# A transformer stack on one core: nine norms moved into the stage before them, and a scan that repeats keys and queries by identity products

## What was changed

Nine of the norm stages are gone (all but the first, the one before the scan, the one before the first expert stage, and the one inside the scan's mixer). The stage in front of each makes a `NextNorm` and calls its pieces: statistics of four tiles as soon as they are added to X, the factors on GpSimd, the application to xn, the transposes and the store to xnT. The gate stage also runs VectorE's gate product one group ahead. In the scan, raw keys and queries of a batch are computed once, split into a high and a low float32r part, and repeated for each j by products with `pick`, columns of the identity; the loop over batches is written out, vT and gT exist once per batch, and the raw products of the second batch are made during steps 2 to 5 of the first. `sq`, `state` and `vk` lie in buffers of the experts. The fetch of the slot embeddings moves from the removed norm stage to the ffn stage behind it, and the slot embeddings' transposes use one PSUM bank in place of two.

```diff
+class NextNorm:
+
+
+
+    def __init__(self, C, S, X, xn, xnT, banks, again=None, columns=None):
+        self.C, self.X, self.xn, self.xnT, self.banks, self.again, self.columns = C, X, xn, xnT, banks, again, columns
+        self.stats, self.moments = S.sb("n_stats", [P, NT, 6]), S.sb("n_moments", [P, NT, 2])
+        self.spread, self.roots = S.sb("n_spread", [P, NCH, 2, TPC]), S.sb("n_roots", [P, NCH, 2, TPC])
+        self.factor = S.sb("n_factor", [P, NCH, TPC])
+        self.counted, self.measured, self.spread_ok = S.sem("n_counted"), S.sem("n_measured"), S.sem("n_spread_ok")
+        self.rooted, self.joined, self.scaled = S.sem("n_rooted"), S.sem("n_joined"), S.sem("n_scaled")
+        self.normed, self.turned, self.stored = S.sem("n_normed"), S.sem("n_turned"), S.sem("n_stored")
+
+    def count(self, dve, n):
+        ins = dve.bn_stats(self.stats[:, n, :], self.X[:, n, :])
+        if n % TPC == TPC - 1:
+            ins.then_inc(self.counted, 1)
+
+    def sum_up(self, dve, g):
+        dve.wait_ge(self.counted, g + 1)
+        for n in range(g * TPC, (g + 1) * TPC):
+            ins = dve.bn_aggr(self.moments[:, n, :], self.stats[:, n, :])
+        ins.then_inc(self.measured, 1)
+
+    def count_group(self, dve, g):
+        for n in range(g * TPC, (g + 1) * TPC):
+            self.count(dve, n)
+        self.sum_up(dve, g)
+
+    def factors(self, pool, g):
+        variance = self.moments[:, g * TPC:(g + 1) * TPC, 1]
+        pool.wait_ge(self.measured, g + 1)
+        if self.again == "rms":
+            pool.tensor_copy(self.spread[:, g, 0, :], variance).then_inc(self.spread_ok, 1)
+            pool.tensor_scalar(self.spread[:, g, 1, :], variance, LN_EPS, None, ALU.add).then_inc(self.spread_ok, 1)
+            pool.wait_ge(self.spread_ok, 2 * g + 2)
+            pool.tensor_tensor(self.roots[:, g, :, :].rearrange("p a t -> p (a t)"),
+                               self.spread[:, g, :, :].rearrange("p a t -> p (a t)"), self.C.half[:, 0:2 * TPC], ALU.pow
+                               ).then_inc(self.rooted, 1)
+        else:
+            grow, add = (1.0 + LN_EPS, LN_EPS * LN_EPS) if self.again == "layer" else (1.0, LN_EPS)
+            pool.tensor_scalar(self.spread[:, g, 0, :], variance, grow, add, ALU.mult, ALU.add).then_inc(self.spread_ok, 1)
+            pool.wait_ge(self.spread_ok, g + 1)
+            pool.tensor_tensor(self.factor[:, g, :], self.spread[:, g, 0, :], self.C.neg_half[:, 0:TPC], ALU.pow
+                               ).then_inc(self.scaled, 1)
+
+    def apply(self, dve, n):
+        g, k = n // TPC, n % TPC
+        if k == 0:
+            if self.again == "rms":
+                dve.wait_ge(self.rooted, g + 1)
+                dve.scalar_tensor_tensor(out=self.factor[:, g, :], in0=self.roots[:, g, 1, :], scalar=RMS_EPS,
+                                         in1=self.roots[:, g, 0, :], op0=ALU.mult, op1=ALU.add).then_inc(self.joined, 1)
+                dve.wait_ge(self.joined, g + 1)
+                dve.reciprocal(self.factor[:, g, :], self.factor[:, g, :]).then_inc(self.scaled, 1)
+            dve.wait_ge(self.scaled, g + 1)
+        ins = dve.tensor_scalar(self.xn[:, n, :], self.X[:, n, :], self.moments[:, n, 0:1], self.factor[:, g, k:k + 1],
+                                ALU.subtract, ALU.mult)
+        if k == TPC - 1:
+            ins.then_inc(self.normed, 1)
+
+    def apply_group(self, dve, g):
+        for n in range(g * TPC, (g + 1) * TPC):
+            self.apply(dve, n)
+
+    def turn(self, pe, g):
+        wait(pe, self.normed, g + 1)
+        wait(pe, self.stored, g + 1 - len(self.banks))
+        for k in range(TPC):
+            mm = pe.transpose(self.banks[g % len(self.banks)][:, k * P:(k + 1) * P], self.xn[:, g * TPC + k, :], self.C.ident[:, :])
+        mm.then_inc(self.turned, 1)
+
+    def store(self, act, g):
+        act.wait_ge(self.turned, g + 1)
+        at, bank = slice(g * CH, (g + 1) * CH), self.banks[g % len(self.banks)]
+        if self.columns is None:
+            act.copy(self.xnT[:, at], bank).then_inc(self.stored, 1)
+        else:
+            act.activation(self.xnT[:, at], bank, ACT.Identity, bias=self.columns[:, 1:2], scale=self.columns[:, 0:1]
+                           ).then_inc(self.stored, 1)
...
@@ -501,6 +585,10 @@
                         down_product(n - 2)
                     if aside is not None:
                         aside.tensor(pe, n)
+                    if n in (12, 16):
+                        norm.turn(pe, n // TPC - 3)
+                for g in (2, 3):
+                    norm.turn(pe, g)
...
@@ -572,9 +667,18 @@
                         split(n // TPC + 2)
                     if n % TPC == 2 and n > TPC:
                         add(n // TPC - 1)
+                    if n % TPC == 3 and n > TPC:
+                        wait(dve, added, n // TPC)
+                        norm.count_group(dve, n // TPC - 1)
+                    if n % TPC == 1 and n > 2 * TPC:
+                        norm.apply_group(dve, n // TPC - 2)
                     if aside is not None:
                         aside.vector(dve, n)
                 add(G - 1)
+                wait(dve, added, G)
+                norm.count_group(dve, G - 1)
+                for g in (G - 2, G - 1):
+                    norm.apply_group(dve, g)
...
-
-                @block.vector
-                def _(dve):
-                    dve.wait_ge(G.loaded, 16 * 9)
-                    for j in range(HD):
-                        for rep, w in ((krep_w, W["Wk"]), (qrep_w, W["Wq"])):
-                            dve.tensor_copy(rep[:, j, :].rearrange("p (h i) -> p h i", i=HD),
-                                            w[:, j:D:HD].unsqueeze(2).to_broadcast([P, H, HD]))
-
-            scan_over_tokens(nc, C, S, W, bf, krep_w, qrep_w, xnT, mixed)
+            scan_over_tokens(nc, C, S, G, E, W, bf, xnT, mixed)
         normalise(nc, C, "mix0_norm", mixed, mixed, gamma=gamma[:, :], beta=beta[:, :])
-        gate_and_project(nc, C, X, xnT, mixed, Wg, Wout)
-
...
+    EXTRA = {2: "v", 3: "f", 4: "k", 5: "q"}
+    pick = S.sb("pick", [P, HD, D], F32R)
+    vT = [S.sb(f"vT{b}", [P, SEQ]) for b in range(BATCH)]
+    gT = [S.sb(f"gT{b}", [P, SEQ]) for b in range(BATCH)]
+    kT = [[S.sb(f"kT{b}_{part}", [P, SEQ], F32R) for part in ("high", "low")] for b in range(BATCH)]
+    qT = [[S.sb(f"qT{b}_{part}", [P, SEQ], F32R) for part in ("high", "low")] for b in range(BATCH)]
+    scratch = ([E.W1T[:, e:e + 2, :].rearrange("p e f -> p (e f)") for e in range(0, NEXP, 2)]
+               + [E.W2T[:, e:e + 2, :, :].rearrange("p e m d -> p (e m d)") for e in range(0, NEXP, 2)])
+    sq, state = scratch[0:2], scratch[2]
+    vk = scratch[3]
     p_k = [S.ps(f"p_k{k}", [P, SEQ]) for k in range(2)]
     p_q = S.ps("p_q", [P, SEQ])
...
+    scanned, summed, out_stored = S.sem("scanned"), S.sem("summed"), S.sem("out_stored")
+    uses = [("k", 0), ("v", 0)]
+    for s in range(STEPS_OF):
+        uses.append(("K", s))
+        if s - 1 in EXTRA:
+            uses.append((EXTRA[s - 1], 1))
+    USE = {entry: k for k, entry in enumerate(uses)}
+    RAW = [("k", 0), ("v", 0), ("f", 0), ("q", 0)] + [(EXTRA[s], 1) for s in sorted(EXTRA)]
+
+    def bank_of(entry):
...
         @block.tensor
         def _(pe):
-            with pe.Fori(0, BATCH) as b:
-                def product(dst, w):
-                    for c in range(SEQ // CH):
-                        mm = pe.matmul(dst[:, c * CH:(c + 1) * CH], w, xnT[:, ds(b * SEQ + c * CH, CH)],
-                                       start=True, stop=True)
-                    return mm
-
-                def k_of(j):
-
-                    if j == 0:
-                        pe.wait_ge(v_stored, b + 1)
+            def free_bank(entry):
+                if USE[entry] >= 2:
...
-                product(p_k[0], W["Wv"][:, :]).then_inc(v_ready, 1)
-                product(p_q, W["Wf"][:, :]).then_inc(f_ready, 1)
-                k_of(0)
-                q_of(0)
-                for j in range(HD):
-                    if j + 1 < HD:
-                        k_of(j + 1)
-                        q_of(j + 1)
-                    if j == 0:
-                        pe.wait_ge(out_stored, b)
-                    pe.wait_ge(sq_done, b * HD + j + 1)
...
+                for c in range(SEQ // CH):
+                    mm = pe.matmul(bank_of(entry)[:, c * CH:(c + 1) * CH], W["W" + what][:, :],
+                                   xnT[:, b * SEQ + c * CH:b * SEQ + (c + 1) * CH], start=True, stop=True)
+                mm.then_inc(raw_ready, 1)
+
+            def repeat(dst, j, parts):
+                for c in range(SEQ // CH):
+                    for x in range(2):
+                        mm = pe.matmul(dst[:, c * CH:(c + 1) * CH], pick[:, j, :], parts[x][:, c * CH:(c + 1) * CH],
+                                       start=(x == 0), stop=(x == 1))
+                return mm
+
+            def k_of(s):
+                b, j = s // HD, s % HD
```

(163 more changed lines are left out.)

209 lines of the change are left out of this document (146 added, 63 removed).

## What the kernel has to compute

```python
x = x + 0.5 * _L0_ffn_ref(_layernorm(x), W1, b1, W2, b2)
x = x + _L0_attn_ref(_layernorm(x), Wq, Wk, Wv, Wf, bf, Wg, Wout, gamma, beta)
x = x + 0.5 * _L0_ffn_ref(_layernorm(x), ...)
x = x + 0.5 * _L1_ffn_ref(_layernorm(x), ...)      # 8 experts, each token goes to one
x = x + _L1_attn_ref(_layernorm(x), ...)           # two stacked causal attentions, projection
x = x + 0.5 * _L1_ffn_ref(_layernorm(x), ...)
x = x + 0.5 * _L2_ffn_ref(_layernorm(x), ...)      # ternary weights, rms norm inside
x = x + _L2_attn_ref(_layernorm(x), ...)           # 16 heads, ALiBi, its own norm inside
x = x + 0.5 * _L2_ffn_ref(_layernorm(x), ...)
x = x + 0.5 * _L3_ffn_ref(_layernorm(x), ...)      # soft mixture over 1024 slots
x = x + _L3_attn_ref(_layernorm(x), ...)           # resonant filter
x = x + 0.5 * _L3_ffn_ref(_layernorm(x), ...)

# inside _L0_attn_ref: q, k, v, fg are (tokens, 16 heads, 8), one step per token
def step(state, inp):
    qt, kt, vt, gt = inp
    state = state * gt[..., None] + vt[..., None] * kt[..., None, :]
    out_t = jnp.einsum('bhij,bhj->bhi', state, qt)
    return (state, out_t)
```

## Baseline

| | |
|---|---|
| time, median of 3 runs | 2395.14 us (2387.44 to 2395.66) |
| profiled execution, its own time | 2387.82 us |
| its span | 2386.0 us |
| mean granted clock of TensorE | 0.919 |
| TensorE busy (matmul) | 2032.1 us, 85% |
| VectorE busy | 1580.3 us, 66% |
| ScalarE busy | 1303.4 us, 55% |
| GpSimd busy | 476.7 us, 20% |

### Profiler output for the unedited kernel

The page is one execution under the profiler, slowest core; times in us unless marked ns, Lnnn a source line. Parts: engine busy times, 40 slices in busy tenths (PEclk is TensorE's granted clock), DMA queues, the critical chain, the costliest instruction groups (busy, mean ns, idle before and its releaser), DMA issues. The chain is left out here.

```text
span 2386.0 us, 38830 instructions
## 1 busy us (share of the span) xinstructions
PE 2032.1 (85%) x13821; PEld 1332.8 (56%) x13821; DVE 1580.3 (66%) x3142; ACT 1303.4 (55%) x2476; POOL 476.7 (20%) x507
## 2 busy tenths in 40 slices
PE   5785573799999983779999999999999977996998
PEld 3453371333333323755666666666666656885888
DVE  6775545888888832457777777777777766456545
ACT  4113342377777771446666666666666645442543
POOL 2001333222211213433222222222222212001000
PEclk8896786699999995879999999999999988997999
DMA  7000023011111101100000000000000013000000
GB/s 175 1 0 1 18 70 118 24 34 36 29 29 29 28 2 44 44 17 3 7 5 6 6 6 7 5 6 5 7 6 5 3 32 93 1 1 1 1 1 19
DMA packets 74056, 55.24 MB, mean 23 GB/s; under 512 B 24559, under 2 KB 65583, under 8 KB 73743
## 3 DMA queue, kind: packets, MB, share of 16 engines
q1 hardware_dynamic: 71374, 47.65, 7.5%
q0 software_dynamic: 2496, 5.13, 0.6%
HBM read 37.51 MB, written 13.93 MB: 22 GB/s over the span
## 5 line engine op out<-in xcount | busy, mean ns | idle before, releaser
L1940 DVE CUSTOM_DVE_ANT_0 mix_h_weights<-mix_h_p_s,mix_h_bias 128x1024 f32<-128x1024 f32 x256 | 312.9, 1222 | 230.3 <-PE mix_h_p_s L1777 180.1
L1473 ACT ACTIVATE mix_a_e<-mix_a_p_e 128x512 f32<-128x512 f32 (+3 forms) x768 | 328.2, 498 | 124.9 <-PE mix_a_p_e L1425 119.2
L1889 ACT ACTIVATE mix_h_weights<-mix_h_weights,mix_h_neg_max 128x1024 f32<-128x1024 f32 x256 | 294.7, 1151 | 89.2 <-DVE mix_h_neg_max L1940 88.8
L1777 PE MATMUL mix_h_p_s<-mix_h_k,mix_h_q 128*128 128x512 f32 x1024 | 331.9, 446 | 2.9 <-POOL mix_h_k L1727 2.9
L1501 DVE TENSOR_REDUCE mix_a_part_max<-mix_a_p_s 128x2 f32<-128x1024 f32 (+1 forms) x256 | 282.7, 1153 | 23.9 <-PE mix_a_p_s L1401 15.1
L1777 PEld LDWEIGHTS mix_h_p_s<-mix_h_k,mix_h_q 128*128 128x128 f32 x1024 | 180.2, 189 | 152.5 <-issue 129.4
L1788 PE MATMUL mix_h_p_t<-ident,mix_h_weights 128*128 128x128 f32 x2048 | 265.3, 272 | 0.0
L1788 PEld LDWEIGHTS mix_h_p_t<-ident,mix_h_weights 128*128 128x128 f32 x2048 | 239.4, 141 | 35.3 <-issue 0.8
L1805 PE MATMUL mix_h_p_y<-mix_h_turned,mix_h_V 128*64 128x512 f32 x1024 | 247.7, 605 | 0.0
L1881 ACT COPY mix_h_turned<-mix_h_p_t 128x512 f32<-128x512 f32 x256 | 150.0, 586 | 169.4 <-PE mix_h_p_t L1788 167.8
L1425 PE MATMUL mix_a_p_e<-mix_qs,mix_ks 50*128 50x512 bf16 (+3 forms) x768 | 186.1, 331 | 15.4 <-ACT mix_a_e L1473 10.7
(11 more groups left out here) (567 smaller groups left out, 3568.1 us busy)
## 6 DMA issues: line engine op xcount, KB each, us to landing
ffn_raw<-in_L_ffn_W_dram SPq DMA_DIRECT2D x8, 512.0 KB, 6.6
mix_qs<-mix_q SPq DMA_DIRECT2D x32, 96.0 KB
mix_ks<-mix_k SPq DMA_DIRECT2D x32, 96.0 KB
mix_qs<-mix_q SPq DMA_DIRECT2D x32, 64.0 KB
mix_ks<-mix_k SPq DMA_DIRECT2D x32, 64.0 KB
ffn_wo<-in_L_attn_Wo_dram SPq DMA_DIRECT2D x64, 32.0 KB, 2.0
ffn_wg<-in_L_ffn_Wg_dram SPq DMA_DIRECT2D x4, 512.0 KB, 7.7
ffn_wu<-in_L_ffn_Wu_dram SPq DMA_DIRECT2D x4, 512.0 KB, 7.2
```

Source lines behind the costliest of these rows:

```text
L1473: act.activation(e[:, (m * NG + n) % 3, j % 2 * 2 + j // 2, 0:w], p_e[at % 3][:, 0:w], ACT.Exp).then_inc(e_done, 1)
L1777: mm = pe.matmul(slot[:, keys], q1[u % 2][:, queries], k[u % 2][:, keys], start=(part == 0), stop=stop, skip_group_check=True)
L1889: act.activation(weights[g % 3][:, :], weights[g % 3][:, :], ACT.Exp, bias=neg_max[:, g % 4:g % 4 + 1], scale=-1.0, accum_out=sums[u % 2][ ...
L1940: dve.tensor_tensor_reduce(weights[g % 3][:, :], p_s[t % 2][:, :], bias[u % 2][:, at:at + SEQ], 1.0, 3.0e38, ALU.add, ALU.min, neg_max[:, ...
```

## Measured

Faster: a run takes 1.6% less time than it did.

| | before | after |
|---|---|---|
| time, median | 2391.29 us (4 runs, 2386.45 to 2395.66) | 2354.29 us (4 runs, 2351.11 to 2355.90) |
| span of the profiled execution | 2386.0 us | 2354.2 us |
| mean granted clock of TensorE | 0.919 | 0.925 |
| TensorE busy | 2032.1 us | 2012.2 us |
| VectorE busy | 1580.3 us | 1588.7 us |

The ratio is 0.9844 with a 95% interval of 0.9817 to 0.9871: 37 us faster (of 2391), between 31 and 44, which is 1.6%. The forecast was 2343 us, a gain of 52.

What follows compares the result with a forecast made beforehand. The kernel was taken as a chain of stages split by barriers, where a lone norm has nothing to hide under; 36, 8 and 13 us sum to 57, less about 5 gives 52, so 2343 us, range 2322 to 2364.

Steps and rivals of the forecast that it cites:

- the same time: Whole kernel: the outcome that the time stays the same, chance 0.04, beside 0.94 for faster and 0.02 for slower.
- A norm that hides leaves 4.8 us behind and gives back 6.6: Norm behind a stage with idle VectorE: only the last group trails, near 4.8 us of 11.4, returning some 6.6.
- the new order of the gates: Gate stage: the new order may add 3 us to the 6.6 us from its hidden norm.
- 36 us from five stages: Two linear ffn, soft output, 16-head attention and gate stages: 6.6 us each, plus 3 at the gate, 36 us.
- copies for TensorE that come late behind the norm's work: Whole kernel: norm work delays VectorE's copies for TensorE, taking about 5 us off the gain.
- 8 us from four stages with their additions in one burst: Resonant, two expert stages and projection: VectorE's work stays in series; with a barrier saved each, 8 us together.
- 13 us from the scan: Scan, paced by VectorE: two waits and the weights' repetition go, three differences come in, 13 us gained.
- both mechanisms: Scan: VectorE's waits for TensorE per step (5.5 us) and between the batches (8.2 us) both go.
- The separate repetition of weights: Scan: this separate work goes, giving 3 us.
- three differences: Scan: three differences of 1.22 us come in on VectorE, against the gain.
- The way to a slower kernel: TensorE's lost rests paid back in clock: 0.919 falling to 0.885 adds 78 us, giving 2421; chance 0.02.

Runs made afterwards that it cites:

- the first repair: The changed kernel with GpSimd's norm factors of group g-1 put ahead of the scale of group g in both linear ffn stages; 2353.93 us, ratio 0.9844.

## Afterwards

### Why the kernel got faster as forecast, by 37 us and not by 52

The kernel went from 2391.3 to 2354.3 us, 37 us faster (31 to 44). The forecast was 2343 us, and 52 us of gain. The time lies inside the forecast range of 2322 to 2364. The chances were less apt: if a gain must be above 2% to be called faster, a gain of 1.6% counts as the same time, which had been given 0.04, though the upper end of the range was itself only 1.3% below the time before.

**The main cause.** Two thirds of the gain come from the moved norms: with the nine norms moved and the old scan the kernel took 0.9896 of its time before (25 us less), with the new scan alone 0.9958 (10 us less), and with both 0.9844. A norm that had stood as a stage of its own now runs, but for its last one or two groups of four tiles, while the stage in front of it waits for TensorE. In the two traces 23.1 us of the gain lie in five such stages: gate 7.2, soft output 5.6, the 16-head attention 5.4, and the two linear ffn stages 2.7 and 2.3. At the end of the soft output stage the time from the last addition to X to the norm's last store fell from 11.39 to 5.04 us, while VectorE's work as a whole stayed (1580 us before, 1589 after). TensorE's clock is no rival for the whole: TensorE was busy 19.9 us less, 17.1 of that inside the scan, where it has less to do, which leaves 2.8 us for all else, the clock included.

**"A norm that hides leaves 4.8 us behind and gives back 6.6": near for the tail, too high for the stage.** The tail is the time from the last addition to X to the norm's last store, 11.4 us before. The forecast let the last group alone trail, and at the soft output that came, with 5.0 us. At the gate (5.6), the attention (6.9) and the linear ffn stages (6.4 and 5.9) the application of the last two groups trails. The 6.9 us at the attention replaced 14.55 us, since this norm takes roots first. What the tail gave, the body in front of it took back in part: it got 2.1 us longer at the attention and 0.4 at the soft output. The gate stage gave 7.2 us against 9.6 forecast: its tail fell by 5.7, and its body by 1.6, where the new order of the gates had been given 3. Its length varied by 2.5 us among kernels with the same code (24.7 to 27.2), so its own share of the miss is not settled.

**"36 us from five stages": the step that failed most is the two linear ffn stages.** They were given 6.6 us each and gave 2.7 and 2.3. Their tails shrank by 5.2 and 5.6 us (from 11.55 to 6.36 and 11.47 to 5.91), but their bodies grew by 2.8 and 3.1. The forecast put 5 us on copies for TensorE that come late behind the norm's work, for the kernel as a whole. It named the right victim, but took the amount of work for the cause, and the bodies of these two stages, the attention and the soft output grew by 8.4 us together. In the first stage it is the order: GpSimd computed the norm's factors only after the next group's scale, 3.6 us after the statistics were there, VectorE waited 2.51 and 2.05 us for them, and the copy that TensorE needed stood behind. With only GpSimd's order changed, and the last scale kept in front, this stage fell from 45.4 to 42.2 us, which is 5.9 less than with its separate norm. With the order changed for every group it fell only to 44.1, since the last scale then came late and VectorE waited 3.54 us for it. The second linear ffn stage fell by 1.0 us with the same order and stays 3.4 us short of its 6.6; what the rest is was not tried. This stage also prepares the slot directions on the same engines.

That GpSimd doesn't pull the ready factors past a scale whose input is missing agrees with the Trainium skill, page "Perfetto Trace Analysis", section "Tensor Engine Instruction (MATMUL, LD_WEIGHTS)", which says that ScalarE, VectorE and GpSimd are strict FIFOs; here the statistics were ready at 1027.25, GpSimd waited for the scale's input until 1028.01, and the factors started at 1030.83, 0.08 us after the scale ended.

**"8 us from four stages with their additions in one burst": wrong in size.** These are the two expert stages, the projection and the resonant stage. Reading them as serial was right: in the resonant stage VectorE worked 11.57 of 14.25 us after, 11.09 of 13.60 before. The forecast then gave each of the four 2 us for overlap and a barrier. By the lengths of these stages in seven profiled kernels, moved norms are worth 1.7 us in all: 1.9 at the projection, whose additions are spaced by TensorE, 0.6 at the second expert stage, and a loss of 0.6 at the resonant stage. With these four norms put back as stages of their own the whole kernel took 2358.8 us (0.9868 of before, 0.9843 to 0.9892), too close to 2354.3 to tell by time alone.

**"13 us from the scan": both mechanisms right, the size 8 (by the stage) to 10 us (by time).** The wait between the batches (8.20 us) and the waits at the steps (5.9 us: ten of 0.42 and two of 0.87) are gone. Two terms were mis-sized. The separate repetition of weights was said to give 3 us. From the norm before the scan to VectorE's first product it was 10.7 us and now 9.8, but this start varies: 10.7 and 11.9 us in the two traces with the old scan, 8.0 to 11.0 in the five with the new one. In both kernels the first product waits for gT, which ScalarE stores last. TensorE now makes the raw keys and ScalarE their high part before the values are stored, at 79.42 us where it had been 79.60, so the removed block gave about 1 us, no more than that spread. And new waits were left out: 2.31 and 0.40 us at the first step, 1.17 and 0.55 at two of the four at which the second batch's raw products go through the same banks, 4.4 us together. VectorE's waits for other engines inside the scan fell from 14.1 to 4.4 us, and three differences took back 2.5.

**What came without being forecast.** Two expert stages that the change doesn't touch got 1.5 and 1.4 us shorter, 2.9 of the 31.8 us between the traces. That is the clock, and without this luck the forecast would have been further off. Rows of the second slot expert stage, the 2 us before its start and its first 4 us, before and after (columns: window, length, busy us and count of TensorE, its weight loads, VectorE, ScalarE and GpSimd, then the granted clock, DMA share, GB/s):

```profile
2282.40:2284.40 2.00, 0.44 (x4) 0.21 (x2) 0.00 (x0) 0.78 (x1) 0.00 (x0) 0.91 0.00 0
2284.40:2288.40 4.00, 3.94 (x22) 3.98 (x23) 0.61 (x2) 2.36 (x5) 0.00 (x0) 0.62 0.00 0
```

```profile
2252.00:2254.00 2.00, 0.45 (x4) 0.21 (x2) 0.00 (x0) 0.78 (x1) 0.00 (x0) 1.00 0.00 0
2254.00:2258.00 4.00, 3.95 (x36) 3.85 (x38) 1.55 (x6) 3.26 (x8) 0.00 (x0) 1.00 0.02 6
```

In both kernels TensorE rested for 1.6 us at the barrier. Before, the clock was at 1.2 GHz for most of the next 4 us; after, it stayed at 2.4 GHz and 36 matmuls ran where 22 had. At the first slot expert stage it was the same, with a rest of 1.9 us before and 1.6 after. Both stages took 26.9 to 27.0 us in both traces that have the norms of before, and 25.5 in all four that have moved norms and the new scan; with moved norms and the old scan they took 25.8 and 27.1. The length of the rest doesn't decide it, nothing in these stages was changed, and what does decide it is not shown, so this gain can't be claimed for the change. The Trainium skill, page "TensorE: Matmul & The Clock Gate", section "What's actually happening", has it that "the default state is throttled, and activity releases the throttle"; the rows of the kernel before agree, in which the clock came back while TensorE worked.

**The way to a slower kernel did not come.** It said that less rest for TensorE might be paid back in clock, down to 0.885. The mean granted clock was 0.925 after and 0.919 before.

### What to carry to other kernels

A stage that stands alone between barriers is worth hiding only beneath a stage in which its own bottleneck engine has idle time: most of VectorE's 8.6 us of norm vanished beneath stages in which it waits for TensorE, and only 1.7 us were won in four stages where VectorE's last additions come in one burst. When work is woven into another stage, look at the program order of every helper engine that serves both, at the first group and at the last: one misplaced pair of GpSimd instructions cost 3 us of a 45 us stage, and the first repair gave more than half of it back at the other end. Price a removed wait together with the ones that the new preparation brings: here 14.1 us of waits in the scan went and 4.4 came.

### What the runs showed of the hardware that was not expected

GpSimd's power of a 128-partition tile takes 1.01 us for 4 columns, 1.67 us for 8 and 2.93 us for 16, so two halves of a norm cost it less than four quarters (3.7 against 4.8 us busy in the resonant stage). And two rests of TensorE of the same 1.6 us, at the same point of the same stage, ended once with the clock at its lower level (0.62 granted in the next 4 us) and once without (1.00).
